# The second MLP of a two-block kernel: 128-token tiles by way of memory, low parts all on VectorE

### What does this kernel compute?

```python
# 48 x 48 tokens (N = 2304), C = 192 channels, hidden 4 * C = 768
def _L0_conv_ref(x, ...):            # attention with relative positions, 12 heads, then an MLP
    ...
def _L1_conv_ref(x, ...):
    residual = x
    h = layernorm(x, g1, be1)
    h = afno2d(h, w1, b1, w2, b2)    # rfft2, two block-diagonal complex layers, irfft2
    h = h + residual
    residual = h
    m = layernorm(h, g2, be2)
    m = gelu(m @ fc1_w + fc1_b, exact) @ fc2_w + fc2_b     # the second MLP
    return m + residual
x = _L0_conv_ref(x, ...)
return _L1_conv_ref(x, ...)
```

### What was edited?

In the second MLP alone, the down projection takes three tiles of 128 tokens instead of four of 96. Its sum needs the residual in tiles of 128 tokens, so each chunk of it is stored to memory and loaded back in the other layout, into one of two buffers; the output is stored from 128-token tiles as well. VectorE writes the low parts of all six hidden tiles, two beside the root of the norm and four behind the norm, and then the low part of the next chunk's input. GpSimd keeps the root and adds the bias row to the reloaded residual behind the low parts. On TensorE the inverse transform of the next chunk stands ahead of the up projection, and the transposes stand ahead of the low products of the down projection. The sum is two instructions, one for each PSUM bank.

```diff
+        x3_d = nc.dram_tensor("x3_d", (N, C), F32).ap()
...
+            x3t = sb("x3t", [128, 2, 3, C], F32, r)
+            y_o = sb("y_o", [128, 3, C], F32, r)
...
-        rows = sb("rows", [T, 4, C])
+        rows = sb("rows", [128, 4, C])
...
             def store_out(c):
                 sp.wait_ge(up1["sum"], c + 1)
-                sp.dma_start(out_t[:, ds(c * CT, CT), :], y_sb[:, :, :]).then_inc(y_out, 16)
+                sp.dma_start(out[c * CW:(c + 1) * CW, :].rearrange("(j p) c -> p j c", p=128), y_o[:, :, :])\
+                  .then_inc(y_out, 16)
+
+            def to_wide_tiles(c):
+                rows_c = x3_d[c * CW:(c + 1) * CW, :]
+                sp.wait_ge(x3_ok, c + 1)
+                sp.dma_start(rows_c.rearrange("(t p) c -> p t c", p=T), x1[:, ds(c * CT, CT), :]).then_inc(x3_out, 16)
+                sp.wait_ge(x3_out, 16 * (c + 1))
+                sp.dma_start(x3t[:, c % 2, :, :], rows_c.rearrange("(j p) c -> p j c", p=128))\
+                  .then_inc(x3t_in[c % 2], 16)
 
             def block1(c, more):
                 if more:
                     load_u2(c + 1)
                 if not is_at(c, 0):
                     store_out(c - 1)
+                if more:
+                    to_wide_tiles(c + 1)
 
             load_u2(0)
+            to_wide_tiles(0)
             chunks(block1)
...
+            def bias_into_wide(c):
+                pool.wait_ge(x3t_in[c % 2], 16 * (c // 2 + 1))
+                x = x3t[:, c % 2, :, :]
+                nc.gpsimd.tensor_tensor(x, x, rows[:, 3:4, :].to_broadcast([128, 3, C]), ALU.add).then_inc(x3b_ok, 1)
+
             def block1(c, more):
-                lo_of_hidden(c, up1, range(POOL_TILES))
                 if more:
                     norm_root(pool, nc, rstd, ln4, c + 1)
-                    bias_into(c + 1, 3, ln4, x3b_ok)
+                pool.wait_ge(up1["lo"], (c + 1) * HM)
+                bias_into_wide(c)
...
             def down(c, i, sems, half_way):
 
+                W, late = (T, (1, 3)) if i == 0 else (128, (1,))
...
                 for tiles in (range(HM - 2), range(HM - 2, HM - 1), range(HM - 1, HM)):
                     pe.wait_ge(sems["hi"], c * HM + tiles.stop)
                     for t in (0, 2):
                         hi_products(t, tiles)
+                if i == 1:
+                    half_way()
                 pe.wait_ge(sems["lo"], (c + 1) * HM)
                 for t in (0, 2):
                     lo_products(t)
-                half_way()
-                for t in (1, 3):
+                if i == 0:
+                    half_way()
+                for t in late:
                     hi_products(t, range(HM))
                     ins = lo_products(t)
...
             def block1(c, more):
 
-                up(c, 1, up1, {2: lambda: inverse_w(c + 1)} if more else {})
+                if more:
+                    inverse_w(c + 1)
+                up(c, 1, up1, {})
                 down(c, 1, up1, lambda: norm_transposed(c + 1, ln4, t4_ps) if more else None)
...
             def block1(c, more):
-                tiles = range(POOL_TILES, HM)
                 if more:
-                    inverse(c + 1, lambda: lo_of_hidden(c, up1, tiles))
+                    inverse(c + 1, lambda: lo_of_hidden(c, up1, range(2)))
                 else:
-                    lo_of_hidden(c, up1, tiles)
-                mlp_sum(c, up1, x3b_ok, lambda: wait_used(dve, y_out, 16 * c))
+                    lo_of_hidden(c, up1, range(2))
+                lo_of_hidden(c, up1, range(2, HM))
+                if more:
+                    lo_of_input(c + 1, 1)
+                dve.wait_ge(up1["dn_ps"], c + 1)
+                dve.wait_ge(x3b_ok, c + 1)
+                wait_used(dve, y_out, 16 * c)
...
+                nc.vector.scalar_tensor_tensor(out=y[:, 0:2 * C], in0=ps[:, 2, 0:2 * C], scalar=1 / WS,
+                                               in1=x3[:, 0:2 * C], op0=ALU.mult, op1=ALU.add)
+                nc.vector.scalar_tensor_tensor(out=y[:, 2 * C:3 * C], in0=ps[:, 3, 0:C], scalar=1 / WS,
+                                               in1=x3[:, 2 * C:3 * C], op0=ALU.mult, op1=ALU.add)\
+                  .then_inc(up1["sum"], 1)
```

More of the change, by code:

```diff
@@ L134, in build @@
             khl = sb("khl", [C2, 2, 4, 2, CW], F16, r)
+        with ExitStack() as r:
+            x3t = sb("x3t", [128, 2, 3, C], F32, r)
+            y_o = sb("y_o", [128, 3, C], F32, r)
         attn = sb("attn", [T, NT, C])
@@ L316, in build @@
         x3b_ok = sem("x3b_ok")
+        x3_out = sem("x3_out")
+        x3t_in = [sem("x3t_in0"), sem("x3t_in1")]
         ln4 = norm_sems("ln4")
@@ L323, in build @@
         x_t = d["x"].rearrange("(t p) c -> p t c", p=T)
-        out_t = out.rearrange("(t p) c -> p t c", p=T)
         NCONST = [0]
@@ L342, in load_weights @@
             for i, nm in enumerate(("L0_conv_mlp_b2", "L1_conv_g1", "L1_conv_be1", "L1_conv_fc2_b")):
-                load(eng, rows[:, i, :], d[nm].rearrange("(o c) -> o c", o=1).to_broadcast([T, C]))
+                load(eng, rows[:, i, :], d[nm].rearrange("(o c) -> o c", o=1).to_broadcast([128, C]))
         def load_transforms(eng):
@@ L801, in bias_into @@
                 x1_c = x1[:, ds(c * CT, CT), :]
-                nc.gpsimd.tensor_tensor(x1_c, x1_c, rows[:, row:row + 1, :].to_broadcast([T, CT, C]),
+                nc.gpsimd.tensor_tensor(x1_c, x1_c, rows[0:T, row:row + 1, :].to_broadcast([T, CT, C]),
                                         ALU.add).then_inc(done, 1)
@@ L823, in _ @@
             skip(NC - 1)
+            def bias_into_wide(c):
+                pool.wait_ge(x3t_in[c % 2], 16 * (c // 2 + 1))
+                x = x3t[:, c % 2, :, :]
+                nc.gpsimd.tensor_tensor(x, x, rows[:, 3:4, :].to_broadcast([128, 3, C]), ALU.add).then_inc(x3b_ok, 1)
             def block1(c, more):
-                lo_of_hidden(c, up1, range(POOL_TILES))
                 if more:
                     norm_root(pool, nc, rstd, ln4, c + 1)
-                    bias_into(c + 1, 3, ln4, x3b_ok)
+                pool.wait_ge(up1["lo"], (c + 1) * HM)
+                bias_into_wide(c)
             norm_root(pool, nc, rstd, ln4, 0)
-            bias_into(0, 3, ln4, x3b_ok)
             chunks(block1)
@@ L1292, in hi_products @@
                         for part in range(2):
-                            mm(down_tile(t), hid[:, m, 0, t * T:(t + 1) * T], w_dn[i][:, part, m, :],
+                            mm(down_tile(t), hid[:, m, 0, t * W:(t + 1) * W], w_dn[i][:, part, m, :],
                                start=(m == 0 and part == 0), stop=False)
@@ L1297, in lo_products @@
                     for m in range(HM):
-                        ins = mm(down_tile(t), hid[:, m, 1, t * T:(t + 1) * T], w_dn[i][:, 0, m, :],
+                        ins = mm(down_tile(t), hid[:, m, 1, t * W:(t + 1) * W], w_dn[i][:, 0, m, :],
                                  start=False, stop=(m == HM - 1))
@@ L1302, in down_tile @@
                 def down_tile(t):
-                    return ps[0:T, 2 + t // 2, (t % 2) * C:(t % 2 + 1) * C]
+                    return ps[0:W, 2 + t // 2, (t % 2) * C:(t % 2 + 1) * C]
                 wait_used(pe, sems["sum"], c)
@@ L1571, in block0 @@
                 nc.vector.tensor_tensor(h1[:, :, :], xh2[1][:, :, :],
-                                        rows[:, 1:2, :].to_broadcast([T, CT, C]), ALU.mult).then_inc(h1_mul, 1)
+                                        rows[0:T, 1:2, :].to_broadcast([T, CT, C]), ALU.mult).then_inc(h1_mul, 1)
                 dve.wait_ge(h1_mul, c + 1)
                 nc.vector.tensor_tensor(h1[:, :, :], h1[:, :, :],
-                                        rows[:, 2:3, :].to_broadcast([T, CT, C]), ALU.add).then_inc(h1_ok, 1)
+                                        rows[0:T, 2:3, :].to_broadcast([T, CT, C]), ALU.add).then_inc(h1_ok, 1)
             chunks(block0)
@@ L1605, in inverse @@
                            lambda: wait_used(dve, t4_ps, c), beside_root)
-                lo_of_input(c, 1)
             def block1(c, more):
-                tiles = range(POOL_TILES, HM)
                 if more:
-                    inverse(c + 1, lambda: lo_of_hidden(c, up1, tiles))
+                    inverse(c + 1, lambda: lo_of_hidden(c, up1, range(2)))
                 else:
-                    lo_of_hidden(c, up1, tiles)
-                mlp_sum(c, up1, x3b_ok, lambda: wait_used(dve, y_out, 16 * c))
+                    lo_of_hidden(c, up1, range(2))
[5 more added lines that the diff above has]
+                wait_used(dve, y_out, 16 * c)
+                x3 = x3t[:, c % 2, :, :].rearrange("p t c -> p (t c)")
+                y = y_o[:, :, :].rearrange("p t c -> p (t c)")
+                nc.vector.scalar_tensor_tensor(out=y[:, 0:2 * C], in0=ps[:, 2, 0:2 * C], scalar=1 / WS,
[3 more added lines that the diff above has]
+                  .then_inc(up1["sum"], 1)
             inverse(0, lambda: None)
+            lo_of_input(0, 1)
```

### What did one profiled run look like?

How to read it: one execution, slowest core, us unless ns; L and a number is a source line. 1 busy time by engine, 2 the same in 40 slices (tenths; PEclk the granted TensorE clock), 3 DMA queues, 4 the chain that set the end, 5 groups by cost and what they waited for, 6 DMA issues and landing times.

```text
span 1112.1 us, 35970 instructions
## 1 busy us (share of the span) xinstructions
PE 1031.7 (93%) x15606; PEld 727.9 (65%) x15606; DVE 848.8 (76%) x1714; ACT 700.5 (63%) x1003; POOL 169.4 (15%) x142
## 2 busy tenths in 40 slices
PE   5876879899999999999999999999989888998998
PEld 3555145665777776677677767676657765775776
DVE  4856968899999999999999999999526765233443
ACT  4666056677777777777777877787865442231554
POOL 4430000910000000000000000000024543001443
PEclk9885579999999999999999999999999999999999
DMA  4698966657474757565656566554400011211110
GB/s 126 163 228 274 245 124 152 108 88 135 81 126 92 115 96 108 96 107 100 104 100 104 105 99 109 95 98 85 80 13 22 24 26 33 66 54 40 41 45 22
DMA packets 83043, 109.17 MB, mean 98 GB/s; under 512 B 14141, under 2 KB 75266, under 8 KB 82693
## 3 DMA queue, kind: packets, MB, share of 16 engines
q1 hardware_dynamic: 82885, 106.87, 48.8%
HBM read 85.40 MB, written 21.44 MB: 96 GB/s over the span
## 4 chain that ended last, share of the span: by engine, by line
PE 70%; DVE 13%; DMA 8%; ACT 4%; issue 3%; POOL 2%; SPq 0%; DVEq 0%; ACTq 0%
PE ps L1044 35%; PE ps L1204 17%; PE ps L1039 15%; DVE mx_p L1499 5%; DVE xh L101 2%; POOL rstd L109 1%; DMA m_d<-mneg 1%; DVE stats L88 1%; DMA rel_d<-stage_lo 1%; PE ps L1057 1%; DVE stage_lo L1468 1%; DMA qv<-m_d 1%; DMA rel<-in_c_rel_w 1%; ACT hid_f L971 1%; PE ps L1150 1%
## 5 line engine op out<-in xcount | busy, mean ns | idle before, releaser
L1499 DVE TENSOR_REDUCE mx_p<-ps 128x1 f32<-128x464 f32 (+1 forms) x1080 | 608.2, 627 | 37.2 <-PE ps L1044 27.5
L921 ACT ACTIVATE prob<-ps 128x768 f32<-128x768 f32 x648 | 495.8, 810 | 188.9 <-PE ps L1044 188.3
L1044 PE MATMUL ps<-kc,qc 112*32 112x464 f16 (+1 forms) x4320 | 462.1, 371 | 8.4 <-issue 4.7
L1044 PE MATMUL ps<-qv,ka 113*32 113x384 f16 x5184 | 405.2, 328 | 11.6 <-DMA qv<-m_d 9.2
L1204 PE MATMUL ps<-prob,v_ext 128*32 128x384 f32 x2592 | 294.6, 487 | 3.9 <-issue 3.4
L1044 PEld LDWEIGHTS ps<-qv,ka 113*32 113x32 f16 x5184 | 213.4, 97 | 88.7 <-issue 31.0
L1044 PEld LDWEIGHTS ps<-kc,qc 112*32 112x32 f16 x4320 | 173.4, 96 | 108.2 <-DVE mx_p L1499 29.4
L1204 PEld LDWEIGHTS ps<-prob,v_ext 128*32 128x32 f32 x2592 | 117.1, 111 | 20.1 <-issue 5.8
L1039 PE MATMUL ps<-w_dn,hid 128*96 128x192 f16 x864 | 76.1, 246 | 8.6 <-DVE hid L1554 6.3
L1039 PEld LDWEIGHTS ps<-w_dn,hid 128*96 128x96 f16 x864 | 71.7, 123 | 14.0 <-DVE hid L1554 7.3
L768 POOL COPY v_ext<-v_all 128x288 f32<-128x288 f32 x12 | 5.0, 426 | 479.7 <-PE ps L1204 479.6
(11 more groups left out here) (106 smaller groups left out, 837.2 us busy)
## 6 DMA issues: line engine op xcount, KB each, us to landing
qv<-rel_d SPq DMA_DIRECT2D x216, 144.0 KB
qv<-kq_d SPq DMA_DIRECT2D x108, 216.0 KB
qc<-rel_d SPq DMA_DIRECT2D x24, 216.0 KB, 4.0
xin<-in_x SPq DMA_DIRECT2D x12, 288.0 KB, 3.6
kq_d<-khl SPq DMA_DIRECT2D x24, 144.0 KB, 2.8
q_h<-kq_d SPq DMA_DIRECT2D x9, 288.0 KB, 4.7
q_w<-qw_d SPq DMA_DIRECT2D x9, 288.0 KB, 6.8
rel_d<-stage_hi SPq DMA_DIRECT2D x4, 648.0 KB, 10.1
```

Source lines behind the costliest of these rows:

```text
L921: nc.scalar.activation(prob[:, s4(p, s), :].rearrange("p (a b) -> p a b", a=2), ps[:, 3 + 2 * (s % 2):5 + 2 * (s % 2), 0:CW], ACT.Exp).the ...
L1044: ins = nc.tensor.matmul(ps[c:c + 32, bank, 0:w], l[:, c:c + 32], r, start=True, stop=True, tile_position=(0, c))
L1499: nc.vector.tensor_reduce(mx_p[:, q * GT + k // MP, k % MP:k % MP + 1], ps[:, slot, 0:min(MW, N - k % MP * MW)], AX, ALU.max).then_inc(uni ...
```

### How long did it take before?

| | before |
|---|---|
| median of 3 runs | 1113.1 us (1109.18 to 1114.78) |
| the profiled execution | 1113.89 us, span 1112.1 us |
| TensorE busy (matmul) | 1031.7 us, 93% |
| VectorE busy | 848.8 us, 76% |
| ScalarE busy | 700.5 us, 63% |
| GpSimd busy | 169.4 us, 15% |
| L1039 down products, both MLPs | x864, 76.1 us |

### What was expected?

TensorE was taken to bound the second MLP's chunks, busy 14.12 of 14.33 us. Six chunks at 1.57 us less gave 1113.1 - 9.4 = 1103.7 us, everything else counted as zero; range 1100.5 to 1107.5 us.

### Faster or slower?

The kernel needs nearly the same time, 0.48% less.

| | before | after |
|---|---|---|
| median of 20 runs | 1111.63 us (1107.63 to 1117.27) | 1105.83 us (1100.13 to 1112.57) |
| ratio, 95% interval | | 0.9952 (0.9935 to 0.9969) |
| the profiled execution's span | 1112.1 us | 1100.7 us |
| up to the first inverse transform | 1013.43 us | 1009.86 us |
| second MLP, from there to the end | 98.67 us | 90.84 us |

The kernel became faster, by 0.5%: 5.3 us by the ratio, 5.8 us by the medians, against the 9.4 us that were forecast. The predicted 1103.7 us is 2.1 us off and its range holds the time. The profiled spans differ by 11.4 us, but only 7.83 us of that lie in the second MLP.

The account below looks back on a forecast made before the run.

Parts of the forecast that it names:

- the 9.4 us that were forecast: Second MLP's down projection: 1.57 us less on TensorE in each of six chunks, 9.4 us together.
- the prediction's core: Down projection on TensorE: three tiles of 128 tokens leave 54 products, 18 fewer, saving 1.57 us a chunk.
- 87 ns for a product: Down projection: a run of 36 products of 192 columns takes 3.14 us, so 87 ns each.
- The step that failed: Inverse transform of the next chunk, moved ahead of the up projection: stays at 1.46 us, with no added cost counted.
- cover for the next input: TensorE's 2.6 + 1.46 us of products cover ScalarE's 2.1 us and VectorE's 0.95 us on the next input.
- the last chunk's sum and store: End of the last chunk: same run of products, then sum and store; only the products' 1.57 us is saved.
- The wait at the start: Second chunk's spectrum lands about 1023 us or later, before its inverse transform; one possible wait, counted as zero.
- Six low parts: All six on VectorE, about 0.56 us each, instead of two: some 2.2 us more on an engine idle half the chunk.
- the store and reload: Round trip of 288 KB through memory: some 2.7 us each, not needed until a chunk later.
- The strongest way to the other side: Down projection products paced by weight load at 4/3 of 87 ns: nothing saved, about 1115 us; slower overall given 0.03.

### Why the prediction held, and where its steps missed

**The main cause.** The kernel is faster because three token tiles of 128 need 18 products of 192 columns fewer per chunk than four tiles of 96, on the engine that sets the end of the stage. That was the prediction's core and it was right. The period of a chunk, from one down projection's start to the next, fell from 14.33 to 13.20 us. With the four narrow tiles put back and all else of the change kept it was 14.70 us. So in the new order the 18 products are worth 1.50 us a chunk, and with narrow tiles everything else together costs 0.37 us.

**The size of that term.** The prediction took 87 ns for a product, by dividing the 3.14 us of 36 products; that duration has the modelled tail of the last one in it. From start to start the products stand 82.5 ns apart, before and after. 18 x 82.5 ns = 1.49 us, in six chunks 8.9 us and not 9.4.

**The step that failed.** The inverse transform ahead of the up projection was put at nothing; the prediction counted it only as cover for the next input. It was not free. The up projection's tiles alternate between two PSUM banks, and the third tile can't start until ScalarE's gelu has read the first. In its old place, between the second and third tile, the inverse transform filled that time. In front, it leaves a gap there: the third tile starts 2.52 us after the first two, where the inverse transform had started 1.95 us after them. That costs 0.58 us a chunk, and 0.50 us in the first one. The last chunk has no inverse transform beside it, and there the gap of 2.52 us stood in the kernel before as well. Over five chunks this is 2.8 us. With a third PSUM bank in the round, and nothing else changed, the period fell from 13.20 to 12.62 us and the second MLP from 90.84 to 87.13 us (0.32 us of that is an earlier load at the start).

**What the forecast left out in the other direction.** The transposes no longer wait for the norm: 0.23 us a chunk, 1.2 us in the five chunks that have them. And the last chunk's sum and store are shorter by 0.54 us (the sum 0.14 us, and from the store's issue to the end 2.7 us instead of 3.1), which the prediction took as unchanged.

**The account of the stage.** 8.9 - 2.8 + 1.2 + 0.5 = 7.8 us, and the second MLP became 7.83 us shorter in the trace. So the forecast of 9.4 us missed the stage by 1.6 us, and it missed by no more because two gains that it left out made up 1.7 us of what it lost.

**The wait at the start.** The prediction named the late load of the second chunk's spectrum and counted it as zero, since the inverse transform's 1.46 us are given back behind it. Zero was right: before the change TensorE waited 0.89 us for the first chunk's input at this place, after it 0.80 us for the load. The first down projection started 0.50 us later than before, and that is the gap before the third tile (2.46 us from the first two instead of 1.96). The late load still has a price beside what the new order could give: with narrow tiles and no round trip ahead of the load, the first down projection began 16.85 us after the first inverse transform, against 17.39 before and 17.89 after.

**VectorE and the round trip.** Both were judged rightly. Six low parts of 0.55 us fit in (busy 8.50 us of a 13.20 us chunk), and the store and reload, 2.6 and 3.0 us, never held up a sum. But low parts on VectorE are not where the gain is: with four of them back on GpSimd, behind the root, the second MLP took 91.02 us against 90.84.

**The strongest way to the other side** was a product with 128 stationary columns paced by its weight load, at 4/3 of 87 ns. It did not happen: the pitch is 82.5 ns with 96 and with 128 columns, and the load itself became shorter, 98 ns in the mean against 123 ns.

**What the other moves are worth.** The kernel before with the wide tiles and the round trip alone, and GpSimd's bias row behind the norm as it was, has a period of 13.73 us: a gain of 0.60 us, not of 1.49. The rest is TensorE waiting for ScalarE's work on the next input, which 18 products no longer cover (0.87 us from start to start). The whole change comes to 13.20 us. So with wide tiles the new order and the shifted low parts gain 0.53 us more, by covering that work, though they open the gap of 0.58 us. Putting only the inverse transform back to its old place in the changed kernel gave 13.81 us, because the norm and with it the low parts came late, and TensorE waited 1.01 us for them. The place of the bias row matters too: with the old order, but the bias row free to run beside the norm, the period was 14.81 us, slower than the 14.33 us of before. There VectorE's last step of the norm took 2.33 us instead of 1.24, and TensorE waited 1.11 us for it.

**What the total says.** The medians of 20 runs differ by 5.8 us, and by the ratio the gain is 5.3 us, with an interval from 3.4 to 7.2 us. The forecast of 9.4 us was 1.6 to 1.8 times that. That its time of 1103.7 us is only 2.1 us off is in part luck: it started from the median of three runs, 1113.1 us, and from the 1111.63 us of twenty it would have been 1102.2 us, 3.6 us off. The prediction gave 0.88 to faster and 0.09 to within 0.5%; the measured 0.48% by the ratio lies just inside that border, with an interval from 0.31 to 0.65%. The interval also stays below the stage's 7.83 us. If the second MLP repeats as its periods do, the stages ahead of it are longer after the change, by 0.6 to 4.4 us. The traces can't show it: those of eight kernels that differ only in the second MLP and its loads reach that stage at times between 1007.58 and 1016.74 us, and the changed kernel's own is 3.57 us earlier than that of the kernel before. Whether the longer loads of the bias rows (128 partitions instead of 96) or something else is behind it stays open.

### What carries over to other kernels?

Before an instruction block is moved, ask what it was hiding where it stood: here 1.3 us of other matmuls between the second and third tile had covered the wait for one of two banks, and a third bank gave the lost 0.58 us a chunk back. Take the cost of a pipelined matmul from start to start over a long run, not from the busy time of a group. And read a stage from its own period when the stages around it scatter by more than the change is worth.

### What did the hardware show that was not expected?

VectorE and GpSimd can hold each other up for whole instructions. Four `tensor_scalar` instructions of 96x192 in 32-bit floats took 1.24 us without GpSimd's work beside them. Beside one GpSimd `tensor_tensor` of 1.52 us they took 2.33 us, and one of the four took 1.46 us of it. Beside four of 0.91 us in a row they took 4.17 to 4.45 us, and in the longest case one of the four took 3.58 us: it ended 0.1 us after GpSimd's last. With the bias row ordered behind them, the four were back at 1.25 us. In the other direction a GpSimd root of 1.01 us took 1.72 us when two low parts on VectorE had begun 0.17 us before it.

The Trainium skill, page "SBUF — State Buffer", section "SBUF: two separate sides", states a rule for a VectorE instruction in a two-port mode, or with two inputs in SBUF against a GpSimd instruction that reads SBUF: the port pair that the two engines share is an exclusive lock held for a whole instruction, not a split of bandwidth, and whoever starts first blocks the other. The held `tensor_scalar` instructions and the root of 1.72 us agree with it. One case does not: with the low parts on GpSimd in the old order, the root began 0.06 us before two low parts on VectorE, which have two inputs in SBUF, and neither was longer for it (1.01 us, and 1.03 us for the two). So which pairs collide is read from the trace.

A load of 128 stationary columns took 98 ns in the mean, one of 96 columns 123 ns, both from 128 partitions in 16 bits. The Trainium skill, page "TensorE: Matmul & The Clock Gate", section "Weight-path perf modes — Fast Weight Load (FWL) and DoubleRow", says that the fast load is on when the number of weights is 128 and the type is not a 32-bit float; the two means agree with it. It changed nothing here: the pitch of the products of 192 columns stayed at 82.5 ns.
